# Scaling the second gated expert matrix on VectorE, in a staging tile with padded rows

**Trace summary.** One profiled execution on the slowest core, in us unless ns is written; L12 is line 12 of the kernel. 1 busy time (PEld: TensorE's weight loads), 2 busy tenths in 40 slices (PEclk: granted clock), 3 DMA queues, 4 the chain that ended last, 5 costly groups with the idle time before them and its releaser, 6 DMA issues.

```text
span 978.5 us, 16484 instructions
## 1 busy us (share of the span) xinstructions
PE 814.4 (83%) x6076; PEld 749.2 (77%) x6077; DVE 704.6 (72%) x772; ACT 687.0 (70%) x1253; POOL 593.7 (61%) x359
## 2 busy tenths in 40 slices
PE   0559784599998999989999899976847899999991
PEld 0325332599998999989999899976735899999990
DVE  4899269588999899999999999998457122222224
ACT  0124787799999999999999999951221466666651
POOL 6534366389997899979999799880001566211110
PEclk9969765699999999999999999997765799999996
DMA  4011300335465564754746457459361223000006
GB/s 89 2 64 73 127 3 24 92 102 144 165 158 187 178 162 134 165 162 114 204 123 177 139 134 212 114 147 314 105 176 43 61 64 64 28 20 20 20 21 201
DMA packets 36003, 110.89 MB, mean 113 GB/s; under 512 B 8072, under 2 KB 15776, under 8 KB 34920
## 3 DMA queue, kind: packets, MB, share of 16 engines
q1 hardware_dynamic: 24888, 76.41, 24.3%
q0 software_dynamic: 8352, 27.07, 14.1%
q10 hardware_dynamic: 2704, 6.61, 1.8%
HBM read 87.10 MB, written 22.97 MB: 112 GB/s over the span
## 4 chain that ended last, share of the span: by engine, by line
PE 49%; DVE 19%; ACT 18%; POOL 7%; issue 5%; DMA 1%; ACTq 0%; DVEq 0%; POOLq 0%; SPq 0%
PE ps L1359 14%; PE ps L1606 11%; DVE arena L829 8%; PE ps L1616 8%; PE ps L1460 7%; ACT arena L1197 6%; ACT arena L1180 4%; POOL arena L610 4%; ACT arena L1183 2%; PE ps L1381 2%; PE ps L1530 2%; PE ps L1419 2%; PE ps L1391 2%; DVE stats L646 1%; ACT arena L1155 1%
## 5 line engine op out<-in xcount | busy, mean ns | idle before, releaser
L829 DVE TENSOR_TENSOR_SCAN arena<-arena,ps 128x1024 f32<-128x1024 f32 x192 | 426.5, 2277 | 27.0 <-PE ps L1460 24.2
L610 POOL TENSOR_TENSOR arena<-arena 128x1024 f32<-128x1024 f32 x192 | 395.2, 2286 | 51.2 <-DVE arena L829 48.0
L1359 PE MATMUL ps<-ident,arena 128*128 128x128 f32 (+3 forms) x2622 | 345.0, 279 | 95.2 <-DVE arena L715 33.8
L1359 PEld LDWEIGHTS ps<-ident,arena 128*128 128x128 f32 (+3 forms) x2622 | 300.5, 143 | 109.9 <-issue 39.9
L1197 ACT ACTIVATE arena<-arena,neg_a 128x510 f32<-128x510 f32 x384 | 241.2, 712 | 0.0
L616 POOL DMA_INDIRECT arena<-x_rows,arena x39 | 37.0, 949 | 119.9 <-DVE arena L1004 96.6
L1024 DVE TENSOR_SCALAR ln_in<-ps 128x768 f32<-128x768 f32 x39 | 37.4, 958 | 98.7 <-PE ps L1606 98.7
L629 POOL DMA_INDIRECT y_rows<-arena x39 | 37.9, 971 | 108.2 <-DVE arena L1029 100.7
L1460 PE MATMUL ps<-arena 128*128 128x128 f32 x768 | 103.0, 278 | 0.0
L1460 PE MATMUL ps<-arena,ln_in 128*128 128x128 f32 x768 | 102.3, 277 | 0.0
L1460 PEld LDWEIGHTS ps<-arena 128*128 128x128 f32 x768 | 94.7, 194 | 0.0
(11 more groups left out here) (209 smaller groups left out, 878.6 us busy)
## 6 DMA issues: line engine op xcount, KB each, us to landing
arena<-b_rows SPq DMA_DIRECT2D x64, 512.0 KB, 3.9
arena<-ws SPq DMA_DIRECT2D x16, 576.0 KB, 6.7
arena<-wf POOLq DMA_DIRECT2D x16, 576.0 KB, 7.2
arena<-hf POOLq DMA_DIRECT2D x16, 576.0 KB, 7.5
gates_dram<-arena SPq DMA_DIRECT2D x4, 1536.0 KB, 5.1
summed_first<-arena SPq DMA_DIRECT2D x8, 576.0 KB, 5.5
summed_second<-arena SPq DMA_DIRECT2D x8, 576.0 KB, 6.5
arena<-gates_dram ACTq DMA_DIRECT2D x3, 1536.0 KB, 10.9
```

The source lines that it names most:

```text
L610: g_.tensor_tensor(state[i % STATES], state[i % STATES], c_bc[u % C_BUFS], ALU.mult).then_inc(s_mul, 1)
L829: v.tensor_tensor_scan(o, a, x, 0.0, ALU.mult, ALU.add).then_inc(s_scan, 1)
L1359: return mm(o, src, ident[at:at + parts, at:at + parts], start=start, stop=True, is_transpose=True, skip_group_check=True)
```

**Old kernel.**

| What | Value |
|---|---|
| median of the timed runs | 980.8 us |
| profiled execution, its own time | 980.35 us |
| profiled execution, span | 978.5 us |
| PE / DVE / ACT / POOL busy, whole span | 814.4 / 704.6 / 687.0 / 593.7 us |
| scans on VectorE (L829), 192 | start of the first 186.3 us, of the last 651.5 us |
| slow weights scaled on ScalarE (L1205), 128x1152, 8 of them | 10.0 us, 1245 ns each |
| slow weights scaled on ScalarE (L1205), 96x1536, 8 of them | 12.5 us, 1564 ns each |
| software DMA queue (issued by GpSimd) | 8352 packets, 27.07 MB |

**Computes.**

```python
def ssm_direction(u, ...):                  # L = 512 (two sequences of 256 here), d = 384, 16 states
    def step(h, xs):
        d_t, u_t, B_t, C_t = xs
        h = exp(d_t[..., None] * A) * h + (d_t * u_t)[..., None] * B_t[:, None, :]
        return (h, einsum('bdn,bn->bd', h, C_t))
...
def body(acc, p):                           # once for each of 8 experts, C = 192, H = 768
    wf1, ws1, hf1, mg1, bb1, wf2, ws2, hf2, mg2, bb2, ge = p
    W1 = wf1 + mg1 * ws1 + hf1              # (192, 768)
    h = jnp.square(jnp.maximum(flat_x @ W1 + bb1, 0.0))
    W2 = wf2 + mg2 * ws2 + hf2              # (768, 192)
    y = h @ W2 + bb2
    return (acc + ge[:, None] * y, None)
```

**Change tried.** The staging tile of the second matrix, 128 partitions x 6 rows x 192 floats, gets a row pitch of 193 floats in place of 192. So each of its rows of 768 bytes stands apart from the next, and one partition is no longer one run of 4608 bytes. All DMAs into and out of this tile (per expert a load and a store by SyncE, two adds by GpSimd) use the padded view. VectorE scales this tile after its unit 2 of 8. ScalarE scales only the first matrix, at its old place. GpSimd waits for both.

```diff
-        used[0] = ARENA - KT * H - HB * C
-        stage1, stage2 = cut([KT, H], parts=KC), cut([HB, C])
+        used[0] = ARENA - KT * H - HB * (C + 1)
+        stage1, stage2 = cut([KT, H], parts=KC), cut([HB, C + 1])[:, :, 0:C]
...
-                    pool.wait_ge(s_slow_w, e + 1)
+                    pool.wait_ge(s_slow_w1, e + 1)
+                    pool.wait_ge(s_slow_w2, e + 1)
                     add_weights(e, wf1, wf2, s_fast)
...
+            def scale_slow(e):
+
+                dve.wait_ge(s_slow, 32 * (e + 1))
+                v.tensor_scalar(stage2, stage2, mg_sb[:, 1, e:e + 1], None, ALU.mult).then_inc(s_slow_w2, 1)
+
...
+                        if blk == DB - 1 and (UG * g + r) % EACH == 2:
+                            scale_slow((UG * g + r) // EACH)
...
                 act.wait_ge(s_slow, 32 * (e + 1))
-                for staged, parts, row in ((stage1, KC, 0), (stage2, P, 1)):
-                    last = a.activation(staged, staged, ACT.Copy, scale=mg_sb[0:parts, row, e:e + 1])
-                last.then_inc(s_slow_w, 1)
+                a.activation(stage1, stage1, ACT.Copy, scale=mg_sb[0:KC, 0, e:e + 1]).then_inc(s_slow_w1, 1)
```

More of the change, by code:

```diff
@@ L375, in build @@
         s_slow = sem("slow_weights_staged")
-        s_slow_w = sem("slow_weights_scaled")
+        s_slow_w1 = sem("slow_first_weights_scaled")
+        s_slow_w2 = sem("slow_second_weights_scaled")
         s_fast = sem("fast_weights_added")
```

**Effect.** The kernel needs nearly the same time, 0.24% more.

The change makes the kernel slightly slower: 982.6 us (median of 36 runs, 980.1 to 985.1) against 979.9 us before, measured beside it. The ratio is 1.0024, with a 95% interval of 1.0016 to 1.0032, which is 1.6 to 3.1 us.

What follows compares the result with a forecast made beforehand. The prediction took all engines as nearly full in the scan stage, GpSimd with only about 16 us to spare. It summed 980.8 + 56 (longer DMA issues from padding) + 8 (moved multiply) = 1045 us, range 984 to 1072.

Steps and rivals of the forecast that it cites:

- within 0.5%: Whole kernel: the class of outcomes less than 0.5% away from the time before; chance 0.09, against 0.83 for slower and 0.08 for faster.
- the price of an issue: GpSimd's DMA issues on the second tile: about 7 ns per run, 640 more runs cost 4.5 us, sixteen add 72 us.
- The split itself: DMAs on the second tile: each goes from 128 runs of 4608 bytes to 768 runs of 768 bytes.
- The step from a held GpSimd to the end: Scan stage: GpSimd, held 452 of 468 us, hides some of 72 us in its spare 16, leaving +56 us.
- the four state buffers: Scan stage: with four state buffers a held GpSimd product soon stalls the scan, so the added time lands on the end.
- landings: GpSimd's adds: shorter runs lengthen transfers, but some 14 us between an expert's adds against 8.3 to landing; costs little or nothing.
- The other term, +8 us for the move: Scan stage: scaling moved from ScalarE to VectorE, 10.0 us off against eight multiplies of 0.8 to 2.8 us; about +8 net.
- ScalarE's relief: Scan stage: 8 scalings of 1245 ns, 10.0 us, leave ScalarE; this pays only in units where ScalarE ends last.
- The way to the other side: If issue cost hangs on partitions, GpSimd loses nothing, ScalarE gains up to 1.3 us per expert, VectorE's multiply hides: 976 us.

**Why the prediction was wrong.**

The prediction was 1045 us, with a range of 984 to 1072; the time is 982.6. The direction was right, but 64 us of slowdown were forecast and 2.4 measured. The outcome, 0.24% slower, lies in the class "within 0.5%", which had a chance of 0.09.

**The main cause of the measured outcome** is the padding of the staging tile. With the padding alone the kernel was 3.6 us slower (2.4 to 4.9). The move of the multiply alone made it 1.3 us faster (0.2 to 2.4). The sum is 2.3 us, as good as the 2.4 us of the change. The padding makes GpSimd take longer to issue its adds, 1682 ns in place of 1214 (fast weights) and 2038 in place of 1517 (hebbian), 16 times, and each issue sets its products back by 0.47 us.

**The step that failed is the price of an issue.** It was taken as about 7 ns for each run of bytes, since the issue took 846 ns for 96 partitions and 1214 for 128; that gave 4.5 us more per issue and 72 us of GpSimd. Measured were 0.47 us more for 640 more runs, 0.73 ns per run, and 16 x 0.47 = 7.5 us of GpSimd. Two tiles that differ in partitions and in bytes per partition don't show which of them sets the price. The two figures even spoke against the runs: a line through them has 368 / 32 = 11.5 ns per run and a fixed part below zero. At 0.73 ns, 128 runs would make up an estimated 0.09 of the 1.2 us of an unpadded issue, so it was nearly all something other than the runs, which no run here names. With 12 rows of 96 floats per partition in place of 6 of 192, 768 more runs added another 0.4 us (median 2060 ns against 1668), 0.5 ns each. The Trainium skill's page "DMA: Bandwidth & Descriptors", section "Anatomy of one DMA — SWDGE (gpsimd) path", says that many descriptors can be emitted before the extra cost shows. The traces agree that a descriptor is cheap, at 0.5 to 0.7 ns per run, but at 640 more runs the cost already shows, and it reaches the end here. The split itself was forecast rightly: the packets grew by 640 per transfer.

**The step from a held GpSimd to the end was wrong in its terms, too.** It was said that GpSimd was held for 452 of the stage's 468 us, that the 16 us to spare hide a part of a longer hold, and that the rest lands on the end. The 452 us came from adding up records that overlap. GpSimd's busy time of 423 us already holds its DMA issues, so it was idle for about 45 us. If idle time were used up first, 7.5 us of hold would have cost nothing; with the padding alone they cost 3.6 us. Holds without padding, by a memset or a product of constants after each of the 16 issues, cost 1.0 us (0.42 us each), 2.1 us (about 0.46 us each) and 5.8 us (about 0.9 us each); 12 padded rows, which delay GpSimd by about 0.87 us each, cost 5.3 us. So about 0.15 to 0.5 of the held time reaches the end. It depends on where the idle time lies: GpSimd waited for a scan before 55 of its 192 products (48 us), but it issues its adds in pairs, one per tile, and it came to 14 of the 16 pairs, and went on from all 16, without a pause. Nor was it the four state buffers that stalled the scans, as had been said: in the traces they wait for their inputs from TensorE, 24.2 us before, 28.5 us with the padding alone, 26.5 to 29.2 us with the two short holds and 30.2 us with the longest (one execution each), since TensorE adds up a product before it spreads the next inputs.

**That the hold is the whole road isn't shown.** At the larger size a hold without padding and the 12 padded rows cost the same within the noise (5.8 us, 3.6 to 7.9, against 5.3 us, 3.5 to 7.1). At the size of the change the two holds cost less than the padding's 3.6 us (2.4 to 4.9): the shorter one's 1.0 us (-0.2 to 2.2) lies below it, the longer one's 2.1 us (0.3 to 3.8) overlaps it. A share of 1 to 2.5 us from elsewhere is possible, and its source is open. It isn't SyncE: with 24 of its transfers split in the same way and GpSimd's issues as before, the time was 0.05% below that of before (0.15% below to 0.06% above). GpSimd's own transfers were not split without the longer issue; their landings grew from 8.3 to 8.7 us, far inside the 14 us or so between an expert's two adds, as had been forecast.

**The other term, +8 us for the move, had the wrong sign.** The multiply was priced at 0.8 to 2.8 us, most of it on the path, which is 6 to 22 us for the eight; with +8 us net, the middle of that leaves about 6 us for ScalarE's relief. The relief was near that: with the second matrix left unscaled the kernel was 5.7 us faster (3.6 to 7.8), out of 10.0 us taken away. It was the multiply that was priced too high, from a row where the same operation took 3535 ns beside a working GpSimd. In the trace before, that operation (L783) takes 2.0, 2.5 and 3.5 us the three times it starts well inside a GpSimd product (L582); the longest, with start and length in us:

```profile
162.53 4.88 POOL L582 TENSOR_TENSOR arena<-arena 128x1536 f32<-128x1536 f32 x1 [2.69 <-DVE arena L784]
164.69 3.54 DVE L783 TENSOR_SCALAR arena<-arena 128x1536 f32<-128x1536 f32 x1 [0.57 <-ACT arena L1155]
```

In the change the order is the other one: the multiply starts right behind a scan, ahead of the product that needs that scan, and takes 0.80 us (at most 1.06). The bill goes to GpSimd: its next product took 2.49 us in place of 2.00. The Trainium skill's page "SBUF — State Buffer", section "Who interferes with whom", says that the two engines share a port pair, and that between a VectorE operation in a two-port mode and one of GpSimd the one that starts first holds it for its whole instruction. The trace agrees with the order (the multiply first, at 327.36, the product at 327.53 and 0.49 us longer). A run that wrote the multiply with other views of the same tile, to take it off those ports, left the instruction unchanged, so the mechanism isn't shown. In all the multiply cost 5.7 - 1.3 = 4.4 us (between 1 and 8, by the ends of the two intervals), of 7.1 us busy, less than the relief.

**The way to the other side** was 976 us, 4.8 us faster, if an issue doesn't hang on the runs. Without the padding the kernel took 978.6 us, 1.3 us faster. The sign was right; the size wasn't, since the multiply was to hide in ScalarE's wait and cost 4.4 us.

**What to carry to other kernels.**

Don't fit a price per descriptor through two transfers that differ in more than their number of descriptors; bound it by both explanations, and let the range's middle not rest on the dearer one. Read an engine's spare time from the union of its records, not from the sum of its groups, and ask where in the stage it lies. The gaps between the rows of the tile cost VectorE's multiply nothing (797 ns against 796), but every DMA into and out of the tile splits, and the engine that issues those DMAs from its own stream of work pays: look there first. Where an operation moves between two nearly full engines, weigh both sides, the relief as well as the burden, and look which of two contending instructions will start first. Other places for the multiply were not tried.

**What the runs showed of the hardware that had not been expected.**

- GpSimd's issue of an accumulating DMA takes 1.20 us for 128 runs, 1.67 us for 768 and 2.06 us for 1536 (medians of the adds of the fast weights), for the same 590 KB on 128 partitions: 0.74, then 0.51 ns per added run. SyncE's issue took 0.43, 0.56 and 0.56 us for the same three shapes.
- Splitting 4608-byte runs into 768-byte ones moved the median landing of GpSimd's adds from 8.3 us (8.1 to 8.4 in the other runs without padding) to 8.7 us only, and 384-byte ones to 9.2 us.
- The 128x1152 float32 multiply on VectorE took 797 ns with and 796 ns without the gaps between its 6 rows, 0.69 ns per element.
- Removing 10.0 us from an engine that was busy 456 of 468 us was worth 5.7 us (3.6 to 7.8) in a stage where three other engines were each busy over 420 us.
